# A DVE share of the last chunk's evictions, an unsplit first graph product, and small loads on a second queue, in a GCN + LSTM kernel

**Trace summary.** One profiled execution on the slowest core, in us unless ns is written; L12 is line 12 of the kernel. 1 busy time (PEld: TensorE's weight loads), 2 busy tenths in 40 slices (PEclk: granted clock), 3 DMA queues, 4 the chain that ended last, 5 costly groups with the idle time before them and its releaser, 6 DMA issues.

```text
span 719.3 us, 10625 instructions
## 1 busy us (share of the span) xinstructions
PE 706.8 (98%) x3774; PEld 459.0 (64%) x3774; DVE 604.6 (84%) x1206; ACT 538.4 (75%) x1200; POOL 101.8 (14%) x110
## 2 busy tenths in 40 slices
PE   7999999999999999999999999999999999999996
PEld 5886755575767656785577555766785555655563
DVE  4799888798989887798889897799698988779896
ACT  2676786769777787759749876867787978687995
POOL 1000000000111010013101010231202310022465
PEclk9999999999999999999999999999999999999998
DMA  6501000020112000021010000120010001000302
GB/s 192 178 31 31 1 1 1 0 89 1 31 59 88 1 31 1 0 55 58 36 30 0 30 1 1 43 81 25 30 59 1 30 30 60 1 31 3 115 29 88
DMA packets 8836, 28.27 MB, mean 39 GB/s; under 512 B 1232, under 2 KB 2640, under 8 KB 7760
## 3 DMA queue, kind: packets, MB, share of 16 engines
q1 hardware_dynamic: 8784, 27.61, 11.2%
HBM read 19.22 MB, written 8.39 MB: 38 GB/s over the span
## 4 chain that ended last, share of the span: by engine, by line
PE 93%; ACT 4%; POOL 1%; DMA 1%; DVE 1%; issue 1%; POOLq 0%; SPq 0%; ACTq 0%
PE ps L1134 14%; PE ps L1135 14%; PE ps L1136 14%; PE ps L1108 11%; PE ps L1148 7%; PE ps L1149 7%; PE ps L1150 7%; PE ps L1161 3%; PE ps L1163 3%; PE ps L1173 3%; PE ps L1174 3%; PE ps L1162 2%; ACT room L735 2%; PE ps L1097 1%; PE ps L1099 1%; PE ps L1098 1%
## 5 line engine op out<-in xcount | busy, mean ns | idle before, releaser
L702 ACT ACTIVATE gate<-ps,gate_bias 128x512 f32<-128x512 f32 (+1 forms) x504 | 294.1, 645 | 66.6 <-PE ps L1150 56.6
L1134 PE MATMUL ps<-h_hi,wih_hi 128*128 128x512 f16 (+1 forms) x408 | 142.1, 348 | 0.0
L1135 PE MATMUL ps<-h_lo,wih_hi 128*128 128x512 f16 (+1 forms) x408 | 141.8, 348 | 0.0
L1136 PE MATMUL ps<-h_hi,wih_lo 128*128 128x512 f16 (+1 forms) x408 | 141.8, 348 | 0.0
L640 POOL TENSOR_TENSOR rstd<-ssq,minus_half 128x2 f32<-128x2 f32 x64 | 59.3, 942 | 485.1 <-ACT junk_act L719 484.8
L711 ACT ACTIVATE gate<-cell 128x512 f32<-128x512 f32 (+1 forms) x144 | 83.9, 589 | 42.6 <-DVE cell L893 27.6
L1148 PE MATMUL ps<-prev_hi,whh_hi 128*128 128x512 f16 (+1 forms) x288 | 99.8, 347 | 0.0
L1149 PE MATMUL ps<-prev_lo,whh_hi 128*128 128x512 f16 (+1 forms) x288 | 99.8, 347 | 0.0
L1150 PE MATMUL ps<-prev_hi,whh_lo 128*128 128x512 f16 (+1 forms) x288 | 99.8, 347 | 0.0
L735 ACT ACTIVATE room<-ps,rstd 128x384 f32<-128x384 f32 x128 | 77.0, 601 | 15.0 <-POOL rstd L640 14.8
L1134 PEld LDWEIGHTS ps<-h_hi,wih_hi 128*128 128x128 f16 x408 | 39.9, 98 | 39.9 <-issue 6.9
(11 more groups left out here) (94 smaller groups left out, 1268.7 us busy)
## 6 DMA issues: line engine op xcount, KB each, us to landing
xt<-x_lanes SPq DMA_DIRECT2D x8, 1024.0 KB, 4.8
xg<-x SPq DMA_DIRECT2D x15, 512.0 KB, 3.7
out<-v SPq DMA_DIRECT2D x14, 512.0 KB, 2.6
room<-w_ih SPq DMA_DIRECT2D x4, 256.0 KB, 4.4
room<-w_hh SPq DMA_DIRECT2D x3, 256.0 KB, 5.4
xg<-x SPq DMA_DIRECT2D x2, 256.0 KB, 3.5
out<-v SPq DMA_DIRECT2D x2, 256.0 KB, 2.2
out<-v SPq DMA_DIRECT2D x4, 128.0 KB, 1.7
```

The lines of the kernel that those rows point to most:

```text
L702: nc.scalar.activation(gate[c % STREAMS][slot_of(unit)][:, g, 0:w], ps[:, BANKS["x", c, unit][j], 0:w], ACT.Tanh if g == GG else ACT.Sigmo ...
L1134: nc.tensor.matmul(o, w_hi[:, g, :], x_hi, start=True, stop=False)
L1135: nc.tensor.matmul(o, w_hi[:, g, :], x_lo, start=False, stop=False)
L1136: last = nc.tensor.matmul(o, w_lo[:, g, :], x_hi, start=False, stop=s == 0)
```

**Old kernel.**

- median of three runs: 722.04 us
- the profiled execution's own time: 721.19 us
- its span: 719.3 us
- PE busy: 706.8 us (98%)
- DVE busy: 604.6 us (84%)
- ACT busy: 538.4 us (75%)
- PE busy in 0-10, 10-20, 20-40 us: 7.21, 8.80, 19.38 us
- PE busy in each 100 us from 100 to 600: 100.00 us
- PE busy in 650-690 us: 39.45 us

**Computes.**

```python
h = relu(adj @ (x @ Wg0 + bg0))
h = relu(adj @ (h @ Wg1 + bg1))
for p in 1..4:                       # windows of p positions
    h[:, last of each window] = lstm_last(Wih[p-1], Whh[p-1], bih[p-1], bhh[p-1], windows(h, p))
x = layernorm(x + h)
k = einsum('bjf,kfo->kbjo', x, W)    # k = 0, 1, 2
out = diag(adj) @ k[0] + triu(adj, 1) @ k[1] + tril(adj, -1) @ k[2] + bias
out = layernorm(x + out)
```

**Modification.** The fourth batch of each quad of the last chunk (3, 7, b, f) is evicted by DVE with two `tensor_scalar` instructions (`eg`) in place of ACT's `ev`; `rr` and `a` wait for both. In the first half chunk z is copied unsplit in fp32 by ACT, a quad at a time (`zf`, into `y`), and `gh` is one fp32 product for each quad. The loads of adj, bg, w and l1 (eight DMAs) are issued by ACT ahead of its first copy. All the tables are ordered anew; their ends are shown.

```diff
+DUAL = (CHUNKS - 1,)
 "SP":
-        ld/.adj xf/0.0 xg/0.0 xg/0.1 ld/.bg ld/.w ld/.l1 ld/.2 xg/1.0 xg/1.1 ld/.3 ld/.4 ld/.post xt/0. xg/2.0
+        xf/0.0 xg/0.0 xg/0.1 ld/.2 xg/1.0 ld/.3 xg/1.1 ld/.4 ld/.post xt/0. xg/2.0 xg/2.1 xg/3.0 xg/3.1 xg/4.0 xt/1.
 "PE":
-        gz/0.0:01 b0/.:2 b1/.:3 gh/0.0:01 gz/0.1:23 gy/0.0:01 gh/0.1:23 gk/0.0:01 gy/0.1:23 gz/1.0:45 gk/0.1:23
+        gz/0.0:01 b0/.:2 gz/0.1:45 gh/0.0:01 b1/.:3 gy/0.0:01 gh/0.1:45 gk/0.0:01 gz/1.0:23 gy/0.1:45 x/0.100:670
 "ACT":
-        ez/0.0 wh/.2 ez/0.1 wh/.3 ek/0.0 wh/.4 ez/1.0 ek/0.1 act/0.100g act/0.100i act/0.100o ez/1.1 th/0.100
+        ld/.adj ld/.bg ld/.w ld/.l1 zf/0.0 zf/0.1 wh/.2 ez/0.1 wh/.3 wh/.4 ek/0.0 ez/1.0 act/0.100g act/0.100i
...
-        sq/7.4 sq/7.5 ev/7.6 ev/7.7 ev/7.4 ev/7.5 sq/7.3 sq/7.2 sq/7.0 sq/7.1 ev/7.3 ev/7.2 ev/7.0 ev/7.1 sq/7.c
-        sq/7.d sq/7.e sq/7.f ev/7.d ev/7.c ev/7.f ev/7.e sq/7.b sq/7.a sq/7.8 sq/7.9 ev/7.a ev/7.b ev/7.8 ev/7.9
+        sq/7.6 sq/7.7 sq/7.5 sq/7.4 ev/7.6 sq/7.3 ev/7.4 ev/7.5 sq/7.0 sq/7.2 sq/7.1 ev/7.0 ev/7.1 ev/7.2 sq/7.c
+        sq/7.f sq/7.d sq/7.e ev/7.d ev/7.c ev/7.e sq/7.b sq/7.9 sq/7.a sq/7.8 ev/7.a ev/7.8 ev/7.9
 "DVE":
-        bb/. zl/0.0 bc/. wg/. gb/. eh/0.0 wl/.2 zl/0.1 ey/0.0 eh/0.1 wl/.3 ey/0.1 el/0.0 wc/. zl/1.0 el/0.1 wl/.4
+        wg/. gb/. bb/. wl/.2 eh/0.0 bc/. zl/0.1 ey/0.0 wl/.3 eh/0.1 wc/. el/0.0 wl/.4 ey/0.1 zl/1.0 c/0.100 hm/0.100
...
+        rr/6.84 ss/6.c4 eg/7.7 vv/6.84 uh/7.c4 ss/6.84 o/6.c4 rr/7.44 ul/7.c4 o/6.84 vv/7.44 ss/7.44 eg/7.3 rr/7.04
+        o/7.44 vv/7.04 ss/7.04 eg/7.f rr/7.c2 rr/7.e2 vv/7.c2 o/7.04 ss/7.c2 eg/7.b vv/7.e2 rr/7.a2 ss/7.e2 vv/7.a2
+        o/7.c2 rr/7.82 ss/7.a2 o/7.e2 vv/7.82 ss/7.82 o/7.a2 o/7.82

+def by_dve(chunk, b):
+    return chunk in DUAL and b % QUAD == QUAD - 1

+                elif kind == "zf":
+                    q = int(what)
+                    if q == 0:
+                        act.wait_ge(first_quad, 1)
+                    elif at := fresh("gcn_sums", ("gz", 0, "0")):
+                        act.wait_ge(S["gcn_sums"], at)
+                    nc.scalar.activation(y[:, q * QUAD:(q + 1) * QUAD, :],
+                                         gcn_bank(("gz", 0, "0"))[:, q * QUAD:(q + 1) * QUAD, :],
+                                         ACT.Copy).then_inc(S["zf_ready"], 1)

+                elif kind == "eg":
...
+                    sums = ps[:, BANKS["w", c, what][0], :]
+                    nc.vector.tensor_scalar(gs[:, slot, b % QUAD, 0:3, :].rearrange("t k d -> t (k d)"), sums[:, 0:3 * D],
+                                            rstd1[:, b:b + 1], None, ALU.mult)
+                    nc.vector.tensor_scalar(gs[0:T - 1, slot, b % QUAD, 3, :], sums[0:T - 1, 3 * D:4 * D],
+                                            rstd1[0:T - 1, b:b + 1], None, ALU.mult).then_inc(S["g_dve_ready"], 1)

                         for k, bank in enumerate(BANKS[token]):
                             some = slice(k * QUAD, (k + 1) * QUAD)
+                            if (c, half) == (0, 0):
+                                if at := fresh("zf_ready", ("zf", 0, str(k))):
+                                    pe.wait_ge(S["zf_ready"], at)
+                                last = nc.tensor.matmul(ps[:, bank, :], wg0_sb[:, :], y[:, some, :], start=True, stop=True)
+                                continue
```

More of the change, by code:

```diff
@@ new lines @@
+        x/0.101:164 gk/0.1:01 gh/1.0:23 gz/1.1:67 x/0.103:540 x/0.102:123 gy/1.0:01 gh/1.1:23 x/0.201:546 gk/1.0:01
+        gz/2.0:23 x/0.200:754 x/0.211:6017 r/0.211 x/1.100:235 x/0.210:4601 r/0.210 x/1.101:723 gy/1.1:01 gh/2.0:23
+        wp/.:5 x/0.301:467 x/0.300:014 gk/1.1:67 gz/2.1:45 gy/2.0:23 x/1.102:016 x/1.103:745 x/0.311:0123
+        x/0.310:6745 r/0.310 r/0.311 gk/2.0:45 x/1.200:670 x/0.320:1236 r/0.320 x/0.321:4570 r/0.321 x/1.210:1236
+        r/1.210 x/0.400:457 x/1.201:012 gh/2.1:45 gz/3.0:67 x/1.300:301 x/0.410:2453 r/0.410 x/1.310:0671 r/1.310
@@ new lines @@
+        x/1.211:2453 x/0.420:0671 r/0.420 r/1.211 x/1.320:0671 r/1.320 x/0.430:2453 x/1.301:067 r/0.430 x/2.101:106
+        x/1.311:7245 r/1.311 x/2.100:317 gy/2.1:23 gh/3.0:45 gk/2.1:23 gz/3.1:45 w/0.5:0 w/0.4:1 x/2.102:672 w/0.6:3
+        gy/3.0:67 w/0.2:4 w/0.7:5 x/2.103:012 w/0.3:6 w/0.0:7 w/0.1:0 x/2.200:351 a/0.44:2 x/1.321:6407 r/1.321
+        w/0.f:5 w/0.c:1 w/0.d:6 w/0.e:4 gk/3.0:23 x/2.201:071 a/0.04:6 w/0.8:4 x/2.210:5072 x/1.400:316 r/2.210
+        x/2.211:3165 w/0.a:0 w/0.b:7 r/2.211 x/2.300:231 w/0.9:7 a/0.c4:0 x/1.410:6253 r/1.410 x/2.301:140
@@ new lines @@
+        x/2.310:7625 r/2.310 gh/3.1:01 x/2.311:3476 x/1.420:2501 r/2.311 r/1.420 x/2.320:3476 x/2.321:2501 r/2.320
+        r/2.321 x/1.430:3472 r/1.430 x/2.400:650 gz/4.0:67 x/3.101:134 x/3.100:250 gy/3.1:23 x/2.410:1450 r/2.410
+        w/1.6:1 w/1.5:2 w/1.7:3 gh/4.0:45 gk/3.1:67 w/1.4:0 a/0.84:3 w/1.2:1 x/2.420:6703 r/2.420 gz/4.1:67
+        x/3.103:245 w/1.3:0 w/1.1:3 x/2.430:2467 r/2.430 x/3.201:501 x/3.102:246 gy/4.0:01 w/1.0:7 gh/4.1:45
+        gk/4.0:01 gz/5.0:23 a/1.04:6 w/1.9:7 x/4.100:016 x/3.211:0231 w/1.8:6 gy/4.1:45 r/3.211 gk/4.1:45
@@ new lines @@
+        x/5.100:273 x/3.430:6452 x/4.410:7013 r/4.410 r/3.430 x/5.101:701 gy/5.1:45 a/1.84:6 x/4.420:3274 r/4.420
+        w/2.0:5 gk/5.1:23 w/2.1:4 w/2.3:0 w/2.2:1 a/1.c4:6 x/5.102:723 x/4.430:4516 r/4.430 x/5.103:072 x/5.200:345
+        w/2.7:2 w/2.4:3 w/2.6:1 w/2.5:0 a/2.04:6 w/2.9:7 w/2.b:1 x/5.201:452 w/2.8:6 x/5.210:0345 r/5.210
+        x/5.211:2670 r/5.211 x/5.300:345 w/2.a:2 a/2.44:0 w/2.d:3 w/2.f:6 x/5.301:745 w/2.c:2 w/2.e:7 x/5.310:1045
+        r/5.310 gh/6.0:23 gz/6.1:67 x/5.311:1042 r/5.311 gy/6.0:67 a/2.c4:3 w/3.5:2 w/3.7:5 w/3.4:4 w/3.6:3
@@ new lines @@
+        gk/6.0:67 gh/6.1:01 a/2.84:2 x/5.320:4530 r/5.320 x/5.321:1672 r/5.321 gz/7.0:01 w/3.3:4 w/3.1:5 w/3.0:3
+        x/6.101:672 x/5.400:016 x/6.100:753 w/3.2:2 gy/6.1:67 gh/7.0:01 a/3.44:3 w/3.f:2 w/3.d:5 w/3.c:4 w/3.e:6
+        a/3.04:7 x/5.410:3014 r/5.410 w/3.9:5 w/3.b:7 w/3.8:6 w/3.a:4 gk/6.1:01 gz/7.1:23 x/5.420:6547 r/5.420
+        x/6.102:012 gy/7.0:45 gh/7.1:01 x/6.103:367 x/5.430:2453 r/5.430 x/6.201:670 x/6.200:124 gk/7.0:67 gy/7.1:01
+        a/3.c4:5 w/4.4:4 w/4.7:3 x/7.101:267 gk/7.1:01 x/6.210:5267 r/6.210 x/7.100:015 x/6.211:2670 r/6.211
@@ new lines @@
+        x/6.300:152 x/7.103:670 w/4.6:1 x/7.102:567 x/6.301:205 w/4.5:1 a/3.84:3 x/7.201:672 x/6.310:3416 r/6.310
+        w/4.1:0 x/7.200:752 w/4.0:3 w/4.3:4 x/6.311:1765 r/6.311 x/6.320:2031 r/6.320 x/7.211:7652 r/7.211
+        x/6.321:0317 r/6.321 w/4.2:6 x/7.210:5203 r/7.210 a/4.04:1 x/6.400:764 w/4.8:5 w/4.9:7 w/4.a:6 w/4.b:4
+        a/4.44:2 x/7.301:031 x/7.300:576 x/6.410:2405 r/6.410 x/7.311:3716 x/7.310:2405 r/7.311 r/7.310 x/6.420:3716
+        x/7.321:2405 r/7.321 r/6.420 x/7.320:2405 r/7.320 w/4.c:1 w/4.e:4 w/4.d:0 w/4.f:5 x/6.430:3762 r/6.430
@@ new lines @@
+        x/7.400:015 a/4.c4:4 w/5.6:3 w/5.5:2 w/5.7:7 w/5.4:6 a/4.84:0 w/5.3:1 w/5.2:5 x/7.410:4307 r/7.410 w/5.1:2
+        w/5.0:6 a/5.44:1 w/5.e:3 w/5.f:0 w/5.d:7 w/5.c:2 a/5.04:1 w/5.b:6 w/5.8:3 x/7.420:4501 r/7.420 w/5.a:2
+        w/5.9:7 a/5.c4:4 w/6.7:5 w/6.4:6 w/6.5:2 w/6.6:3 a/5.84:4 x/7.430:0172 r/7.430 w/6.1:6 w/6.0:3 w/6.3:7
+        w/6.2:2 a/6.44:4 w/6.d:5 w/6.c:6 w/6.f:3 w/6.e:7 a/6.04:4 w/6.8:2 w/6.b:5 w/6.9:6 w/6.a:3 a/6.c4:7 w/7.6:4
+        w/7.7:6 w/7.4:2 w/7.5:7 a/6.84:3 w/7.3:5 w/7.0:0 w/7.2:1 w/7.1:4 a/7.44:6 w/7.d:7 w/7.c:3 w/7.f:2 w/7.e:6
@@ new lines @@
+        sq/0.4 act/2.102g act/2.102i ev/0.5 ev/0.4 sq/0.6 act/2.102o th/2.102 th/1.311 th/2.101 sq/0.2 sq/0.7
+        act/2.103g ev/0.6 ev/0.7 sq/0.3 sq/0.0 act/2.103i sq/0.1 act/2.103o ev/0.3 ev/0.2 ev/0.1 ev/0.0 act/2.200g
+        th/2.103 act/2.200i act/2.200o act/1.321g act/1.321i th/2.200 act/1.321f sq/0.f act/1.321o sq/0.c sq/0.d
+        sq/0.e ev/0.c ev/0.d ev/0.e ev/0.f th/1.321 ek/3.0 act/2.201g act/2.201i sq/0.8 act/2.201o th/2.201
+        act/1.400g act/1.400i act/1.400o act/2.210g th/1.400 act/2.210i act/2.210f act/2.210o th/2.210 sq/0.a sq/0.b
@@ new lines @@
+        act/2.400g act/2.400i th/1.430 act/2.400o th/2.400 ez/4.0 act/3.101g act/3.101i act/3.101o act/3.100g
+        act/3.100i act/3.100o act/2.410g act/2.410i act/2.410f act/2.410o sq/1.6 sq/1.5 th/3.100 sq/1.7 th/2.410
+        th/3.101 ev/1.7 ev/1.6 ek/3.1 sq/1.4 ev/1.4 ev/1.5 sq/1.2 act/2.420g act/2.420i act/2.420f act/2.420o
+        th/2.420 ez/4.1 act/3.103g act/3.103i sq/1.3 act/3.103o sq/1.1 th/3.103 ev/1.3 ev/1.2 act/2.430g act/2.430i
+        act/2.430f act/2.430o act/3.201g act/3.201i th/2.430 act/3.201o th/3.201 act/3.102g act/3.102i act/3.102o
@@ new lines @@
+        act/3.301g act/3.300o act/3.301i act/3.301o sq/1.d ez/5.1 sq/1.e th/3.300 sq/1.f th/3.301 sq/1.c ev/1.f
+        ev/1.e ev/1.d ev/1.c act/4.211g act/4.211i act/4.211f act/4.211o th/4.211 act/3.311g act/3.311i act/3.311f
+        act/3.310g act/3.311o act/3.310i th/3.311 act/3.310f act/3.310o th/3.310 act/3.321g act/3.321i act/3.321f
```

(142 more changed lines are left out.)

285 lines of the change are left out of this document (73 added, 212 removed), and 4 rows, old and new, of the table n.

**Predicted.** PE was taken as without idle time from 40 to 650 us, so only head and tail could move the end: 722.0 - 1.8 (tail) - 0.3 (head) = 719.9 us, range 717.3 to 722.4 us.

**Effect.** The kernel needs nearly the same time, 0.42% more.

The changed kernel takes 725.37 us (median of six runs, 724.83 to 725.91), the kernel before 722.62 us beside it. The ratio is 1.0042 (95% interval 1.0031 to 1.0054): slower by 2.75 us, or 0.4%, where 719.9 was forecast.

The account below looks back on a forecast made before the run.

Parts of the forecast that it names:

- The head: Start of the kernel: PE's 1.50 us wait for DVE's wg_lo goes, a later eh returns most; 0.3 us gained.
- the load that the forecast held responsible: Head: the load before ACT's wh/.2, which started at 11.41 us; wl/.2 needs wh/.2 and eh stands behind wl/.2.
- The loads: Head: the same bytes lie ahead on two queues, so the load is hardly earlier; wh/.2 done at 12.6 us.
- The middle: Between 40 and 650 us: PE has no idle time, so the new order can give nothing there.
- The tail: From about 693 us: ACT's chain loses one eviction in four, at most 2.9 us; 1.8 us counted.
- a largest saving of 2.9 us: Tail: four evictions of 0.73 us each taken off ACT's chain of waits, at most 2.9 us.
- the estimate of 0.7: Tail: one eviction on DVE takes 0.7 us, 2.8 us in all, from 0.69 us for 128x512 out of PSUM.
- The strongest way to the other side: Head and tail: wl/.2's load lands 2 us later and holds eh and PE; tail saves nothing; about 723.7 us.

**Why the prediction was wrong.**

**The main cause.** The new list of DVE puts the first half chunk's eh (the relu behind the unsplit product) behind gb and wl/.2, two pieces of weight preparation for later, and gb waited for a load until 11.40 us. eh started at 14.16 us in place of 12.2, PE stood 1.84 us, and its granted clock fell to 0.50, the 1.2 GHz level, from 16 to 18 us; the next product took 3.44 us in place of 2.05. With those words of DVE's list moved and nothing else, the kernel took 722.89 us against 725.37 and was level with before (ratio 0.9995, 0.9983 to 1.0007). The first LSTM product moved by the same amount, from 25.64 to 23.15 us. In a profile of the changed kernel with the last chunk's evictions on ACT again, whose head is the same but whose clock did not fall, the product behind eh started 0.61 us earlier and took 2.05 us, and the first LSTM product started at 23.64 us: so, by these single profiles, about 1.4 us of the 2.5 are the clock's and 1.1 us the delay's.

**The head: the step that failed.** The forecast counted 0.3 us gained at the head. It saw that the first half's gh would lose its wait of 1.50 us, and that eh would end at 15.1 us in place of 13.6, and set the one against the other. But that wait lies ahead of eh on the same path, so the time at which eh ends already holds it. What counts is when gy, the product that needs eh, can start, and ahead of gy PE has the same words in both lists. Before, gy started without a wait, because gz of the second half stood between gh and gy and covered eh:

```profile
13.86 1.95 PE L1108 MATMUL ps<-wg_sb,h 128*128 128x128 f32 x16
```

The new list of PE moves that gz ahead of gh, and the cover is gone. By the forecast's own 15.1 us gy would have started at least 1.2 us later than before; it started at 15.43, 1.57 us later. So this step had the wrong sign before any clock is counted. The times of eh themselves came out nearly right (wl/.2 done at 14.2 us against 13.9, eh at 15.4 against 15.1), but by luck: the load that the forecast held responsible was used at 10.11 us and not at 11.4, and gb's load, which it did not name, made up for it. With all three changes and the old lists up to the tail, gz stands behind gh and eh ahead of wl/.2; there gy started at 13.45 us without a wait and the first LSTM product at 25.11, against 25.86 before:

```profile
13.45 1.95 PE L1159 MATMUL ps<-wg_sb,h 128*128 128x128 f32 x16
```

(In the changed kernel that product's 25.64 us cannot be set against before, because gk of the second half comes only behind it.) What was missing besides is what PE does behind an idle stretch: the clock, 1.4 us, had no place in the sum. The Trainium skill, "TensorE: Matmul & The Clock Gate", section "What's actually happening", says that the throttled clock is the default and that activity releases it; the trace agrees as far as it goes, with 0.50 behind a stretch in which PE worked 1.41 of 4 us, and shows also that nearly the same wait passed at 1.00 in another run.

**The loads.** The forecast held that a second queue would bring the load for wl/.2 hardly earlier. It came 1.3 us earlier, and that changed nothing, because gb's load then held the list. With the small loads on SP again the kernel took 725.74 us: the load for wl/.2 was late then, and wl/.2 held eh as before.

**The middle.** The forecast said that between 40 and 650 us the order can give nothing, and read that as no change. A full engine can gain nothing from a new order, but it can lose: PE idles 0.37 us between 100 and 200 and 1.23 us between 200 and 300 us in the changed kernel, and these waits return in all four profiles of kernels with this order, 2.0 us between 40 and 690 us, against 0.9 us in the two profiles with the old lists and the new tail. The longest of them hangs on a POOL root of 2.91 us that runs beside a DVE add of 1.92 us. By times this share is not settled: all three changes with the old lists up to the tail took 721.29 us, 1.6 us under the kernel with only the head of DVE's list mended, and the intervals of the two ratios overlap.

**The tail.** One eviction in four on DVE was forecast to give 1.8 us, put at two thirds of a largest saving of 2.9 us (two thirds are 1.9). The tail shrank from 42.4 to 41.1 us, and with the tail's change alone the kernel took 721.79 us beside 722.61 (ratio 0.9981, 0.9963 to 0.9998). So the mechanism was right; the size came out lower, 1.3 us by the traces and 0.8 us by the medians, with an interval that still holds the 1.8. The reason given, that DVE has little room, shows in its busy share: 29.41 of the last 33.80 us. An eviction costs DVE 0.61 + 0.34 us in two instructions that overlap, 0.78 us from the first start to the next instruction (701.13 to 701.91), against the estimate of 0.7. The timeline of the kernel after shows the new wait:

```profile
715.26 0.61 DVE L1015 TENSOR_SCALAR room<-ps,rstd 128x384 f32<-128x384 f32 x1
...
715.79 0.34 DVE L1017 TENSOR_SCALAR room<-ps,rstd 127x128 f32<-127x128 f32 x1
...
716.18 0.70 PE L1230 MATMUL ps<-room,adj 128*128 128x256 f32 x2 [1.19 <-DVE room L1017]
```

**The strongest way to the other side** was named as a late load for wl/.2 that holds eh and with it PE, together with a tail that saves nothing, 723.7 us. The first half came true without that load being late; the tail did save, and the time was worse still, by the clock and, as far as the traces show, by the waits in the middle.
